# Gated graph network on one core: nodes in runs of 128, adjacency loaded ahead of the first x

### Which function is being tuned?

```python
h = jnp.maximum(_layernorm(x, axis=-1), 0.0)
...
for _ in range(T):                       # T = 3
    a_in = jnp.einsum('nm,bmd->bnd', in_mat, h)
    a_out = jnp.einsum('nm,bmd->bnd', out_mat, h)      # in_mat = out_mat = adj
    av = jnp.concatenate([a_in, a_out], axis=-1)
    z = jax.nn.sigmoid(_lin(av, w3_w, w3_b) + _lin(h, u3_w, u3_b))
    r = jax.nn.sigmoid(_lin(av, w4_w, w4_b) + _lin(h, u3_w, u3_b))
    hv = jnp.tanh(_lin(av, w5_w, w5_b) + _lin(r * h, u5_w, u5_b))
    h = (1.0 - z) * h + z * hv
...
x = x + h
```

### What was edited?

Node 128m + p now stands on partition p, block m. The adjacency is loaded first, in four loads of 128 rows, each with a semaphore of its own; the first x follows in two loads of half. Each adjacency block is turned when it has landed, with contiguous columns, into a bank that holds one block of 128 target nodes for all four blocks of sources. 10 identity turns stand ahead of the adjacency's and 14 between these and the turns of the first graph. The first aggregation takes all high by high passes, then low by high, then the turn of u3, then the passes with the low adjacency. VectorE takes the low part of the first adjacency block ahead of the statistics, the other three behind the split of the first graph.

```diff
-        x_v = x.rearrange("(g s) (p m) d -> g s p m d", s=SETS, m=M)
-        out_v = out.rearrange("(g s) (p m) d -> g s p m d", s=SETS, m=M)
+        x_v = x.rearrange("(g s) (m p) d -> g s p m d", s=SETS, m=M)
+        out_v = out.rearrange("(g s) (m p) d -> g s p m d", s=SETS, m=M)
...
-        WARMING = 23
+        WARMING = 10
...
             if name == "adj":
-                return adjT_hi[:, m, :], adjT_lo[:, m, :]
+                rows = slice(k * P, (k + 1) * P)
+                return adjT_hi[:, :, rows], adjT_lo[:, :, rows]
...
+        def prep_bank(i):
+
+            ps = bank[PREP_BANK[i]][:, :]
+            return ps.rearrange("p (m n) -> p m n", m=M) if PREP[i][0] == "adj" else ps
...
-            load_x(0, 0)
-            sp.dma_start(adj_rows[:, :, :], adj.rearrange("(q k) n -> q k n", k=M)).then_inc(adj_loaded, 16)
+            adj_by_rows = adj.rearrange("(k q) n -> k q n", k=M)
+            for k in range(M):
+                sp.dma_start(adj_rows[:, k, :], adj_by_rows[k]).then_inc(adj_loaded[k], 16)
+            halves = [parts_of_bank(t) for t in range(2)]
+            sp.dma_start(x_in[0][:, halves[0], :], x_v[0, 0][:, halves[0], :]).then_inc(half_loaded, 16)
+            sp.dma_start(x_in[0][:, halves[1], :], x_v[0, 0][:, halves[1], :]).then_inc(x_loaded[0], 16)
...
+            sp.wait_ge(half_loaded, 16)
             for s in range(SETS):
                 keep_x(0, s)
...
                 if name == "adj":
-                    if m == 0:
-                        pe.wait_ge(adj_loaded, 16)
-
-                    cols = adj_rows[:, :, :].rearrange("q k (p m) -> q k m p", m=M)
-                    for k in range(M):
-                        last = pe.transpose(dst[:, k * P:(k + 1) * P], cols[:, k, m, :], ident[:, :])
+                    pe.wait_ge(adj_loaded[k], 16)
+                    for m in range(M):
+                        cols = slice(m * P, (m + 1) * P)
+                        last = pe.transpose(dst[:, cols], adj_rows[:, k, cols], ident[:, :])
...
+                pe.wait_ge(prep_hi, M)
                 for t in range(2):
                     pe.wait_ge(first_hi, t + 1)
-                    pe.wait_ge(prep_hi, 2 * t + 2)
                     one_pass(t, hn_hi, adjT_hi)
+                for t in range(2):
                     pe.wait_ge(first_lo, t + 1)
                     one_pass(t, hn_lo, adjT_hi)
-                    pe.wait_ge(prep_lo, 2 * t + 2)
+                prepare(M)
+                pe.wait_ge(prep_lo, M)
+                for t in range(2):
                     one_pass(t, hn_hi, adjT_lo)
-                    if t == 0:
-                        prepare(4)
...
-            for _ in range(WARMING):
-                pe.transpose(turned[0][:, 0:P], ident[:, :], ident[:, :])
-            prepare(0)
-            prepare(1)
-            turn_first(0)
-            prepare(2)
-            turn_first(1)
-            prepare(3)
+            def warm_up(turns):
+                for _ in range(turns):
+                    pe.transpose(turned[0][:, 0:P], ident[:, :], ident[:, :])
+
+            warm_up(WARMING)
+            for k in range(M):
+                prepare(k)
+            warm_up(WARMING + 4)
+            for t in range(2):
+                turn_first(t)
...
+            for k in range(M):
+                prepare(k)
             split_half(0, 0, 0)
-            prepare(0)
-            prepare(1)
             split_half(0, 0, 1)
-            prepare(2)
-            prepare(3)
...
-                dve.wait_ge(x_loaded[0], 16)
+                dve.wait_ge(half_loaded, 16)
...
                 dve.bn_aggr(mean_var[0][:, 1, :], stats[:, 1, :]).then_inc(half_stats, 1)
+                dve.wait_ge(x_loaded[0], 16)
                 dve.bn_stats(stats[:, 2, :], x_in[0][:, 2, :])
...
+            prepare(0)
             statistics_by_halves()
             normalise_by_halves()
             split_half(0, 0, 0)
-            prepare(0)
-            prepare(1)
             split_half(0, 0, 1)
-            prepare(2)
-            prepare(3)
+            for k in range(1, M):
+                prepare(k)
             take_first_turned()
             prepare(M)
```

More of the change, by code:

```diff
@@ L111, in gated_graph_network @@
         pool_passed, dve_passed, sp_passed = sem("pool_passed"), sem("dve_passed"), sem("sp_passed")
-        adj_loaded = sem("adj_loaded")
+        adj_loaded = [sem(f"adj{k}_loaded") for k in range(M)]
+        half_loaded = sem("half_loaded")
         w_loaded = {n: sem(f"{n}_loaded") for n in w_rows}
@@ L118, in gated_graph_network @@
         out_stored = [sem(f"out_stored{s}") for s in range(SETS)]
-        x_v = x.rearrange("(g s) (p m) d -> g s p m d", s=SETS, m=M)
-        out_v = out.rearrange("(g s) (p m) d -> g s p m d", s=SETS, m=M)
-        PREP = [("adj", m) for m in range(M)] + [(n, 0) for n in ("u3", "w4", "w3", "w5", "u5")]
+        x_v = x.rearrange("(g s) (m p) d -> g s p m d", s=SETS, m=M)
+        out_v = out.rearrange("(g s) (m p) d -> g s p m d", s=SETS, m=M)
+        PREP = [("adj", k) for k in range(M)] + [(n, 0) for n in ("u3", "w4", "w3", "w5", "u5")]
         PREP_BANK = [4, 5, 6, 7, 4, 6, 7, 6, 7]
         BANK_FREE = {M: 1, M + 1: 3, M + 2: 4, M + 3: M + 2, M + 4: M + 3}
-        WARMING = 23
+        WARMING = 10
         SUMMED = ["w4", "w3", "w5"]
@@ L131, in prep_parts @@
         def prep_parts(i):
-            name, m = PREP[i]
+            name, k = PREP[i]
             if name == "adj":
-                return adjT_hi[:, m, :], adjT_lo[:, m, :]
+                rows = slice(k * P, (k + 1) * P)
+                return adjT_hi[:, :, rows], adjT_lo[:, :, rows]
             return (wT_hi[name][:, :, :].rearrange("p c d -> p (c d)"),
                     wT_lo[name][:, :, :].rearrange("p c d -> p (c d)"))
+        def prep_bank(i):
+            ps = bank[PREP_BANK[i]][:, :]
+            return ps.rearrange("p (m n) -> p m n", m=M) if PREP[i][0] == "adj" else ps
         def unit(p, j, c=C - 1):
@@ L557, in prepare @@
                 act.wait_ge(prep_turned, i + 1)
-                copy(prep_parts(i)[0], bank[PREP_BANK[i]][:, :]).then_inc(prep_hi, 1)
+                copy(prep_parts(i)[0], prep_bank(i)).then_inc(prep_hi, 1)
             def slot(p, j, opening, last):
@@ L732, in prepare @@
                 hi, lo = prep_parts(i)
-                low(lo, bank[PREP_BANK[i]][:, :], hi).then_inc(prep_lo, 1)
+                low(lo, prep_bank(i), hi).then_inc(prep_lo, 1)
             def take_hidden(p, j):
```

### What did one profiled run look like?

The page is one execution under the profiler, slowest core; times in us unless marked ns, Lnnn a source line. Parts: engine busy times, 40 slices in busy tenths (PEclk is TensorE's granted clock), DMA queues, the critical chain, the costliest instruction groups (busy, mean ns, idle before and its releaser), DMA issues.

```text
span 932.6 us, 11954 instructions
## 1 busy us (share of the span) xinstructions
PE 926.1 (99%) x4107; PEld 767.3 (82%) x4107; DVE 705.3 (76%) x1244; ACT 492.5 (53%) x812; POOL 23.8 (3%) x27
## 2 busy tenths in 40 slices
PE   9999999999999999999999999999999999999997
PEld 8888888888888888888888888888888888888886
DVE  6878877678777787778877688766887579866765
ACT  5555455555654455555654555545555555555543
POOL 3000000000000000000000000000000000000000
PEclk9999999999999999999999999999999999999999
DMA  6221332213322233232232322313233222331112
GB/s 226 91 91 50 124 143 91 90 67 134 113 90 102 77 113 112 90 113 89 90 135 87 116 76 104 135 71 109 90 112 135 70 87 90 135 121 60 46 46 91
DMA packets 55503, 93.55 MB, mean 100 GB/s; under 512 B 7232, under 2 KB 40512, under 8 KB 55360
## 3 DMA queue, kind: packets, MB, share of 16 engines
q1 hardware_dynamic: 55488, 93.35, 27.9%
HBM read 44.05 MB, written 40.89 MB: 91 GB/s over the span
## 4 chain that ended last, share of the span: by engine, by line
PE 98%; DMA 1%; DVE 0%; ACT 0%; issue 0%; SPq 0%; DVEq 0%
PE bank L353 97%; DMA adj_rows<-in_adj 1%; PE bank L415 1%; PE bank L388 0%; PE bank L399 0%; DVE h_last L756 0%; DVE cand L754 0%; DVE x_out L762 0%; PE bank L366 0%; ACT cand L634 0%; PE bank L375 0%; SPq L219 0%; DVEq L753 0%
## 5 line engine op out<-in xcount | busy, mean ns | idle before, releaser
L827 DVE TENSOR_TENSOR rh<-r_buf,hf 128x512 f32<-128x512 f32 x96 | 65.7, 691 | 131.7 <-ACT r_buf L591 131.7
L353 PE MATMUL bank<-adjT_hi,hn_hi 128*128 128x512 f32 x376 | 146.3, 389 | 0.0
L353 PE MATMUL bank<-adjT_lo,hn_hi 128*128 128x512 f32 x376 | 146.3, 389 | 0.0
L353 PE MATMUL bank<-adjT_hi,hn_lo 128*128 128x512 f32 x376 | 146.3, 389 | 0.0
L615 ACT ACTIVATE cand<-bank,gate_bias 128x512 f32<-128x512 f32 x94 | 64.9, 690 | 98.0 <-PE bank L353 97.9
L514 ACT ACTIVATE a_hi<-bank 128x512 fp32r<-128x512 f32 x96 | 56.7, 592 | 109.8 <-PE bank L353 108.9
L591 ACT ACTIVATE r_buf<-bank,gate_bias 128x512 f32<-128x512 f32 x96 | 66.2, 690 | 68.7 <-PE bank L353 68.7
L645 DVE TENSOR_TENSOR a_lo<-bank,a_hi 128x512 fp32r<-128x512 f32 x96 | 65.5, 683 | 43.1 <-ACT a_hi L514 43.1
L514 ACT ACTIVATE u_kept<-bank 128x512 f32<-128x512 f32 x96 | 57.5, 599 | 72.9 <-PE bank L353 72.9
L769 DVE TENSOR_TENSOR cand<-z_buf,cand 128x512 f32<-128x512 f32 x94 | 63.0, 670 | 26.7 <-ACT cand L615 26.6
L353 PEld LDWEIGHTS bank<-adjT_lo,hn_hi 128*128 128x128 f32 x376 | 70.6, 188 | 14.7
(11 more groups left out here) (106 smaller groups left out, 1861.9 us busy)
## 6 DMA issues: line engine op xcount, KB each, us to landing
h_bounce<-h_blocks SPq DMA_DIRECT2D x47, 512.0 KB, 2.6
h_nodes<-h_bounce SPq DMA_DIRECT2D x188, 128.0 KB, 2.8
x_in<-in_x SPq DMA_DIRECT2D x16, 512.0 KB, 4.3
x_out<-x_in SPq DMA_DIRECT2D x16, 512.0 KB, 2.8
f_bounce<-f_blocks SPq DMA_DIRECT2D x15, 512.0 KB, 2.6
f_feats<-f_bounce SPq DMA_DIRECT2D x60, 128.0 KB, 2.8
out<-x_out SPq DMA_DIRECT2D x14, 512.0 KB, 2.7
w_rows<-in_L_gnn_w_w SPq DMA_DIRECT2D x3, 512.0 KB, 8.3
```

What stands on the lines that cost most here:

```text
L353: last = pe.matmul(dst[:, :], w, m, start=start and i == 0, stop=stop and i == len(passes) - 1, skip_group_check=onto)
L827: dve.tensor_tensor(rh[:, c, :], r_buf[:, c, :], hf[s][:, c, :], ALU.mult).then_inc(rh_ready, 1)
```

### How fast was the old version?

| | us |
|---|---|
| time, median of 3 (lowest, highest) | 934.31 (934.1, 934.57) |
| the profiled execution: its time, its span | 934.48, 932.6 |
| busy: TensorE, VectorE, ScalarE, GpSimd | 926.1, 705.3, 492.5, 23.8 |

### What was expected?

TensorE, busy 926.1 of 932.6 us, was taken as the chain, so only the opening could move: first aggregation +0.6 us, w5 turn +0.2, sum +0.8, giving 935.1 us, range 933.6 to 937.0.

### Faster or slower?

Change in run time: +0.27%.

| | before | after |
|---|---|---|
| time, median (lowest to highest), us | 934.46 (934.1 to 934.85) | 936.82 (936.53 to 938.15) |
| ratio, 95% interval | | 1.0027 (1.0018 to 1.0035) |
| span of the profiled execution, us | 932.6 | 934.9 |

The kernel became slower by 2.4 us, a quarter of a per cent. The page of the kernel after: span, busy time of each engine, and the shares of the chain of waits.

A forecast was written before the change was run, and what follows sets the result against it.

The forecast's parts named there:

- The 16 adjacency turns come off the chain: Opening: with the adjacency landing first, its 16 turns no longer delay the first aggregation, a gain of about 2.2 us.
- 0.95 us from the first half to the statistics of block 2, 2.92 us on to the last normalised block: Opening, graph 0: statistics and normalising of x, formerly hidden behind the adjacency's load, join the chain with these two times.
- The first half of x lands at about 6.1 us: Opening loads: landing behind the adjacency, from bytes moved plus about 0.75 us from last byte to landing; second half at 6.8.
- Four turns and a pass of semaphores add 0.5 behind the last normalised block: Opening, before the first aggregation: this last 0.5 us puts its start at 10.5 us against 9.88, so +0.6 us.
- The turn of w5 comes 0.2 us late: After u3's later turn: VectorE reaches w4's low part some 1.5 us later and w5's turn waits, an estimated 0.2 us.
- The rival, TensorE's first 12 products at half rate for 2.75 us more: First aggregation: a waiting gap between turns may halve TensorE's rate, ending at about 937.9 us; no separate chance given.

### Why was the prediction right, and which of its terms failed?

The forecast was 935.1 us in a range of 933.6 to 937.0, a small loss from an opening whose chain would change hands. Measured: 936.82 us against 934.46, a loss of 2.4 us where 0.8 was forecast. The mechanism held and one term was mis-sized. The range held with 0.2 us to spare. Of the three outcomes, a change within 0.2% had got a chance of 0.78 and slower 0.17; measured is 0.27% (0.18 to 0.35), so the less likely one most probably came.

**Main cause.** The adjacency now stands ahead of the first x in the one DMA queue. Before, x landed at 4.2 us and its statistics and normalising ran while the adjacency was still on its way (landed 6.8). Afterwards x lands at 7.6, and 4.6 us of dependent work on VectorE, GpSimd and TensorE stand between that and the first aggregation, which starts at 12.19 us instead of 9.88. TensorE is busy from there on up to the last 8 us, so the end moves by the same 2.3 us. Shown from two sides: with only the two load lines exchanged in the old kernel it took 938.08 us instead of 934.56 (the traced execution 936.67, with x landing at 6.90 and the aggregation from 12.10); with only the new node layout in the old kernel, the order kept, it took 935.14, and 935.08 with the adjacency in four loads as well. That leaves 1.7 of the 2.4 us to the order of loads and what was rearranged around it. The parts don't add up to the whole: the changed kernel turns all of the adjacency ahead of x, and so its path from landing to aggregation is 4.57 us where the bare exchange has 5.17.

**"The 16 adjacency turns come off the chain": right.** They end at about 7.6 us, and identity turns and 1.6 us of idle follow before the first turn of x.

**"0.95 us from the first half to the statistics of block 2, 2.92 us on to the last normalised block": right,** measured 0.95 and 2.90 to 2.92. The forecast had read them off the same operations in the trace before.

**"The first half of x lands at about 6.1 us": the step that failed.** It landed at 7.6, 1.5 us later, which is nearly all of the 1.6 us missing from the forecast; what else was off cancels (0.2 us too little for turns, 0.2 too much for w5, below), and that is luck. It was worked out from the bytes that the queue had moved by then, with the rate and the lag of large pieces (4 and 8 KB). Two things were wrong with that. The queue with smaller pieces and six loads moved less: the 1.31 MB were moved at about 6.3 us instead of 5.4. And from moved to landed it took 1.3 us instead of 0.75: the 16 engines ended 1.8 us apart, half of them by 6.5 us, and the last one counts. With one adjacency load in the changed kernel the half landed at 6.9 us, and the time came down to 936.11 once TensorE had been kept busy; so about half of the miss goes with the four loads in this order. With the nodes as before it was 8.0 us with four loads and 6.6 with one. The other half is there without them: with one load the bytes were moved by 6.1 us and landed 0.8 later, so the lag was as forecast, but the queue had moved 0.18 MB by 3 us where it moved 0.35 before.

**"Four turns and a pass of semaphores add 0.5 behind the last normalised block": 0.72.** The four turns of the second half of x hold 0.66 us of the chain, where four turns behind other work held 0.44 before.

**"The turn of w5 comes 0.2 us late": did not happen.** It was to wait for VectorE, which reaches w4's low part later now that u3 is turned behind 16 of the 24 products. The difference to before is 2.31 us at the first aggregation and 2.30 at the products behind the last weight's turn.

**The rival, TensorE's first 12 products at half rate for 2.75 us more: not in the change, but close by.** In the changed kernel the first three adjacency turns still ran at half rate (421 ns each) and the fourth across the step (351); the others, the turns of x and the products ran at full rate (273 ns in the median for a turn). In a variant with one adjacency load, TensorE stood idle from 3.9 to 6.3 us, and all 16 turns took 421 ns: 3.67 us for the 16, where 23 identity turns ahead left 1.97. That variant took 937.90 us; with 23 identity turns instead of 10 ahead, and VectorE's adjacency part moved out of the way of the statistics, 936.11.

**What stays open.** Why some engines fall behind. In the changed kernel eight adjacency pieces took 0.74 to 1.39 us where the median is 0.084; that was laid to the four loads, but with four loads behind x in the old kernel the median time was the same as with one (935.08 and 935.14 us), one load of 8 KB pieces ahead of x had eight pieces of 1.0 to 1.3 us too, and with the new layout and one load the adjacency landed 0.9 us late with no such piece. Four loads also put the issue of x at 2.62 us instead of 1.25; no run separates that from the slow pieces. Nor is it shown why the bare exchange of the two loads ran at 938 us in four of five executions, when the profiled one ran at 936.7. TensorE at half rate for a stretch would fit: it idles for 2.9 us ahead of the turns of x there, 16 turns at half rate instead of full would cost an estimated 1.7 us (0.213 against 0.109 us from one to the next), and the mean granted clock of the four is 0.996 to 0.998 against 1.000 in the profiled one (though 0.998 stands beside ordinary times of other kernels too). None of the four has a trace, so this isn't shown. An undoing of the order inside the changed kernel was to bring 933.6 to 934.6 us and gave 936.11, as its rival had said: the adjacency behind x landed late (8.8 us for the last block) and its turns ran at half rate. So inside the changed kernel the exchange gave back 0.7 of the 2.4 us; what it gives with TensorE kept at full rate wasn't run.

### What carries over to other kernels?

When two inputs share a queue, load first the one with the longer chain of dependent work behind it, not the larger one: price each order as landing plus what follows up to the point where both meet. Take a landing from a load of the same piece size and the same place in the queue, and reckon with the slowest engine; a landing worked out from bytes moved was 1.5 us too hopeful here. And when a wait at the start is made longer, see that TensorE has something to turn in it.

### What did the runs show of the hardware?

- TensorE starts at half rate, and the granted-clock column doesn't show it: it reads 1.00 in every window of the opening. The trace's own record of the clock has its first entry, at full clock, only at 4.5 us in the changed kernel, 6.7 in the kernel before and 11.8 in the variant with one load and 10 identity turns, just where the turns go from 421 to 273 ns; before it, 1.00 means that nothing is recorded. The end of the half rate isn't fixed by the program: behind the same 23 identity turns from 1.54 us on the first entry stands at 5.5, 6.7, 6.7 and 7.4 us in four programs that differ only in their loads and the node layout. What TensorE did before matters as well: with 10 identity turns and then 2.35 us of idle, 16 turns took 3.67 us; with 23 and 0.65 us of idle 1.97 us. From one turn to the next it is 0.213 us against 0.109, the factor of two between 1.2 and 2.4 GHz. The Trainium skill, "TensorE: Matmul & The Clock Gate", "Part 1: The HAM clock gate", says that the array starts at the lower of these and is let up by activity; the trace agrees, with the 23 identity turns of the kernel before at 0.225 us each from 1.54 us on, and turns of the same size later at 0.11 to 0.12.
- DMA pieces of 1, 2, 4 and 8 KB took 46, 84, 159 and 317 ns in the median on one engine, so the 1 KB piece is the dearest by the byte (22 bytes per ns against 24 to 26). By these the new pieces would cost the first x an estimated 0.2 us (32 KB per engine); in the old kernel with the new layout it landed at 4.1 us instead of 4.2.
- Loads that one queue holds in order don't finish in order across the engines: in the changed kernel an engine had finished the second half of x at 6.5 us and another the first half at 7.6. Between the first and the last engine of one load lay 0.5 us before and 1.8 us after.
- Past the opening none of it matters: with x and the result in 1 KB pieces for all 16 graphs, the stretch from the first aggregation to the end was the same within 0.1 us.
